# A factorised-interaction network: second C tiles, B by TensorE or by DMA in turn, gathers in threes

## What was changed

Unit 1 and later make B 0 and B 2 by matmul, and B 1 and B 3 by DMA and a ScalarE copy, both of the latter into the second PSUM buffer. ScalarE copies B 3 between the two halves of G. There are two sets of C tiles, used by even and odd units; SyncE issues a unit's C loads ahead of its A loads. GpSimd waits for tile 0 to be stored before it gathers tile 1, and from there pauses after every three gathers in place of six, with a memset of 768 columns in place of 512.

```diff
-PAUSE = 512
+PAUSE = 768
-BURST = 6
+BURST = 3
...
-    return j + 1 if u == 0 else NJ + u
+    return j + 1 if u == 0 else NJ + NJ // 2 * (u - 1) + j // 2 + 1
...
-        C = [sb(f"C{i}", [128, COLS]) for i in range(NI)]
-        B_sb = [sb(f"B_sb{k}", [128, COLS]) for k in range(NJ - 1)]
+        C = [[sb(f"C{e}{i}", [128, COLS]) for i in range(NI)] for e in range(2)]
+        B_odd = [sb(f"B_odd{k}", [128, COLS]) for k in range(NJ // 2)]
...
             for f in range(F):
                 gather(0, f, gathered_part[f // FR])
+            pool.wait_ge(part_stored[NI - 1], 16)
             for t in range(1, TILES):
...
             def load_b(u, k):
-                j = k + 1
+                j = 2 * k + 1
...
             for i in range(NI):
                 load_a(1, i)
-            sp.wait_ge(z_ready, made_x1(0, NI - 1))
             for i in range(NI - 1):
                 load_c(1, i)
...
                 if u == 2:
-                    for k in range(NJ - 1):
+                    for k in range(NJ // 2):
                         load_b(u - 1, k)
                     store_tile(1)
                 if u % 2 == 0:
                     wait_stored(sp, u // 2)
+                sp.wait_ge(z_ready, made_x1(u - 2, NI - 1))
+                for i in range(NI - 1):
+                    load_c(u, i)
                 for i in range(NI):
                     if u >= AS:
                         sp.wait_ge(z_ready, made_x2(u - AS, NP2 - NI + i))
                     load_a(u, i)
-                sp.wait_ge(z_ready, made_x1(u - 1, NI - 1))
-                for i in range(NI - 1):
-                    load_c(u, i)
...
                     if n == 0 and u > 1:
                         turn_x2(u - 1)
+                        make_b(u, 2)
                     cross2(u, n)
                     if n == 0 and u == 1:
                         turn_x2(u - 1)
-                    if n in (2, 5) and u == 0:
-                        make_b(u, n // NI + 2)
+                    if n == 2 and u < 2:
+                        make_b(u, 2)
+                    if n == 5 and u == 0:
+                        make_b(u, 3)
...
             def copy_c(u):
-                act.wait_ge(z_ready, made_x1(u - 1, NI - 1))
+                if u >= 2:
+                    act.wait_ge(z_ready, made_x1(u - 2, NI - 1))
...
             def copy_b(u, k):
                 act.wait_ge(b_in[k], 32 * u)
-                if k > 0:
-                    act.wait_ge(z_ready, made_x2(u, NI * k - 1))
+                if k == 1:
+                    act.wait_ge(z_ready, made_x2(u, NI * 2 - 1))
                 else:
                     act.wait_ge(z_ready, made_x2(u - 1, NP2 - 1))
-                nc.scalar.copy(ps_b[(k + 1) % 2][:, :], B_sb[k][:, :]).then_inc(b_copied, 1)
+                nc.scalar.copy(ps_b[1][:, :], B_odd[k][:, :]).then_inc(b_copied, 1)
...
                 if u > 0:
-                    copy_b(u, 1)
                     copy_x2_rows(u - 1)
-                    copy_b(u, 2)
-                if u == 1:
-                    copy_c(2)
...
                 if u > 0:
-                    for q in range(2):
-                        copy_g(u - 1, q)
+                    copy_g(u - 1, 0)
+                    copy_b(u, 1)
+                    copy_g(u - 1, 1)
+                if u == 1:
+                    copy_c(2)
```

More of the change, by code:

```diff
@@ L135, in cin_tower @@
         A_in = [[sem(f"A_in{a}{i}") for i in range(NI)] for a in range(AS)]
-        C_in = [sem(f"C_in{i}") for i in range(NI)]
-        b_in = [sem(f"b_in{k}") for k in range(NJ - 1)]
+        C_in = [[sem(f"C_in{e}{i}") for i in range(NI - 1)] for e in range(2)]
+        c2_in = sem("c2_in")
+        b_in = [sem(f"b_in{k}") for k in range(NJ // 2)]
         quarters_in = [sem(f"quarters_in{e}") for e in range(2)]
@@ L223, in load_c @@
                 src = rows_of(u, FR * i, HR).rearrange("t f c -> (t f) c").unsqueeze(1)
-                sp.dma_start(C[i][:, :], src.to_broadcast([HR, FR, COLS])).then_inc(C_in[i], 16)
+                sp.dma_start(C[u % 2][i][:, :], src.to_broadcast([HR, FR, COLS])).then_inc(C_in[u % 2][i], 16)
             def load_c2_half(i):
-                half = C[NI - 1][64:128, :] if i == 0 else C[NI - 1][0:64, :]
+                half = C[0][NI - 1][64:128, :] if i == 0 else C[0][NI - 1][0:64, :]
                 src = rows_of(0, FR * i, FR).rearrange("t f c -> (t f) c").unsqueeze(1)
-                sp.dma_start(half, src.to_broadcast([FR, FR, COLS])).then_inc(C_in[NI - 1], 16)
+                sp.dma_start(half, src.to_broadcast([FR, FR, COLS])).then_inc(c2_in, 16)
             def load_b(u, k):
-                j = k + 1
+                j = 2 * k + 1
                 if k == 0:
@@ L237, in load_b @@
                 if u > 1:
-                    sp.wait_ge(b_copied, (NJ - 1) * (u - 2) + k + 1)
+                    sp.wait_ge(b_copied, NJ // 2 * (u - 2) + k + 1)
                 for q in range(2):
                     src = x1_sb[u % 2][H * q + j:H * (q + 1):NJ, :].unsqueeze(1)
-                    sp.dma_start(B_sb[k][:, HALF * q:HALF * (q + 1)], src.to_broadcast([HR, FR, HALF]))\
+                    sp.dma_start(B_odd[k][:, HALF * q:HALF * (q + 1)], src.to_broadcast([HR, FR, HALF]))\
                         .then_inc(b_in[k], 16)
@@ L316, in cross1 @@
                 if i < NI - 1:
-                    dve.wait_ge(C_in[i], 16 * (u + 1))
+                    dve.wait_ge(C_in[u % 2][i], 16 * uses(u))
                 elif u == 0:
-                    dve.wait_ge(C_in[i], 32)
+                    dve.wait_ge(c2_in, 32)
                 else:
@@ L322, in cross1 @@
                 after(dve, z_used, s - ZR + 1)
-                nc.vector.tensor_tensor(Z[s % ZR][:, :], A[u % AS][i][:, :], C[i][:, :], ALU.mult).then_inc(z_ready, 1)
+                nc.vector.tensor_tensor(Z[s % ZR][:, :], A[u % AS][i][:, :], C[u % 2][i][:, :], ALU.mult).then_inc(z_ready, 1)
             def cross2(u, n):
@@ L327, in cross2 @@
                 if i == 0:
-                    if u == 0 or j == 0:
+                    if u == 0 or j % 2 == 0:
                         dve.wait_ge(b_made, made_b(u, j))
                     else:
-                        dve.wait_ge(b_copied, (NJ - 1) * (u - 1) + j)
+                        dve.wait_ge(b_copied, NJ // 2 * (u - 1) + j // 2 + 1)
                 after(dve, z_used, s - ZR + 1)
@@ L541, in copy_c @@
                 for i in range(NI - 1):
-                    act.wait_ge(C_in[i], 16 * (u + 1))
-                act.wait_ge(z_ready, made_x1(u - 1, NI - 1))
-                nc.scalar.copy(C[NI - 1][0:64, :], C[1][64:128, :]).then_inc(c_copied, 1)
-                nc.scalar.copy(C[NI - 1][64:128, :], C[0][0:64, :]).then_inc(c_copied, 1)
+                    act.wait_ge(C_in[u % 2][i], 16 * uses(u))
+                if u >= 2:
+                    act.wait_ge(z_ready, made_x1(u - 2, NI - 1))
+                c = C[u % 2]
+                nc.scalar.copy(c[NI - 1][0:64, :], c[1][64:128, :]).then_inc(c_copied, 1)
+                nc.scalar.copy(c[NI - 1][64:128, :], c[0][0:64, :]).then_inc(c_copied, 1)
             def copy_b(u, k):
                 act.wait_ge(b_in[k], 32 * u)
-                if k > 0:
-                    act.wait_ge(z_ready, made_x2(u, NI * k - 1))
+                if k == 1:
+                    act.wait_ge(z_ready, made_x2(u, NI * 2 - 1))
                 else:
                     act.wait_ge(z_ready, made_x2(u - 1, NP2 - 1))
-                nc.scalar.copy(ps_b[(k + 1) % 2][:, :], B_sb[k][:, :]).then_inc(b_copied, 1)
+                nc.scalar.copy(ps_b[1][:, :], B_odd[k][:, :]).then_inc(b_copied, 1)
             def copy_x2(u):
```

## The computation

```python
e = jnp.stack([tbl_f[ids[:, f]] for f in range(24)], axis=1)      # (1024, 24, 16)
Xk = X0 = e
for W in (W0, W1, W2):                                            # 64 outputs each
    Wr = W.reshape(24, Xk.shape[1], 64)
    Xk = jnp.einsum('bfd,bhd,fho->bod', X0, Xk, Wr)
    outs.append(Xk.sum(axis=2))
h = jnp.concatenate(outs + [dense_ctx], axis=1)
h = jnp.maximum(h @ W_top1 + b_top1, 0.0)
h = jnp.maximum(h @ W_top2 + b_top2, 0.0)
y = h @ W_top3
```

## Where the time went without the edit

| | before |
|---|---|
| median of 3 runs (lowest to highest) | 467.52 us (465.19 to 468.87) |
| the profiled execution, its own time | 462.2 us |
| its span in the profile | 460.4 us |
| granted TensorE clock, mean | 0.911 of full speed |
| TensorE matmul busy | 347.0 us (75%) |
| VectorE busy | 289.0 us (63%) |
| ScalarE busy | 188.7 us (41%) |
| GpSimd busy | 207.7 us (45%) |
| DMA moved | 73.61 MB |

### Its profile

How to read it: one execution, slowest core, us unless ns; L and a number is a source line. 1 busy time by engine, 2 the same in 40 slices (tenths; PEclk the granted TensorE clock), 3 DMA queues, 4 the chain that set the end, 5 groups by cost and what they waited for, 6 DMA issues and landing times.

```text
span 460.4 us, 5818 instructions
## 1 busy us (share of the span) xinstructions
PE 347.0 (75%) x2184; PEld 150.4 (33%) x2184; DVE 289.0 (63%) x277; ACT 188.7 (41%) x337; POOL 207.7 (45%) x224
## 2 busy tenths in 40 slices
PE   0064600299249877989999989989899999999977
PEld 0061200122022312334434433534334345443454
DVE  2011100099157959887998969788869898898600
ACT  1000000205026326637565544647364656745432
POOL 5777777562734636566566756665500000000000
PEclk9997665599759997999999989999989999999989
DMA  3447900007898999899989989998969899540000
GB/s 93 80 103 172 201 10 6 5 4 157 192 230 203 231 260 257 176 235 246 259 163 248 241 175 230 242 243 157 239 158 236 162 243 252 144 136 2 2 1 0
DMA packets 59262, 73.61 MB, mean 160 GB/s; under 512 B 31489, under 2 KB 36609, under 8 KB 59234
## 3 DMA queue, kind: packets, MB, share of 16 engines
q1 hardware_dynamic: 53090, 71.66, 66.8%
q0 software_dynamic: 6144, 1.59, 3.1%
HBM read 48.05 MB, written 1.58 MB: 108 GB/s over the span
## 4 chain that ended last, share of the span: by engine, by line
PE 51%; issue 22%; DVE 10%; DMA 7%; ACT 6%; SPq 2%; another core or an unknown queue 2%; ACTq 0%; DVEq 0%
PE ps_x L356 32%; PE ps_tower L356 8%; DVE Z L333 7%; DMA C<-x_scratch 5%; PE ps_turn L356 4%; PE ps_b L356 4%; DVE Z L323 2%; ACT ps_b L554 1%; DMA x_scratch<-x_rows 1%; ACT G L584 1%; PE ps_turn L409 1%; PE ps_turn L401 1%; SPq L241 1%; PE ps_tower L362 1%
## 5 line engine op out<-in xcount | busy, mean ns | idle before, releaser
L177 POOL DMA_INDIRECT x_rows<-tbl,ids_sb x192 | 192.4, 1002 | 114.0 <-issue 46.2
L333 DVE TENSOR_TENSOR Z<-A,ps_b 128x1024 f32<-128x1024 f32 x192 | 222.4, 1215 | 23.5 <-PE ps_x L356 12.1
L356 PE MATMUL ps_x<-Z,w_sb 128*64 128x512 f32 x768 | 189.3, 614 | 0.7 <-ACT x_sb L559 0.7
L323 DVE TENSOR_TENSOR Z<-A,C 128x1024 f32<-128x1024 f32 x48 | 58.0, 1223 | 75.6 <-DMA C<-x_scratch 40.7
L356 PEld LDWEIGHTS ps_x<-Z,w_sb 128*64 128x64 f32 x768 | 51.5, 141 | 81.6 <-issue 63.8
L554 ACT COPY ps_b<-B_sb 128x1024 f32<-128x1024 f32 x45 | 46.4, 1032 | 39.7 <-DVE Z L333 24.7
L537 ACT COPY x_sb<-ps_x 128x512 f32<-128x512 f32 x16 | 9.5, 592 | 123.7 <-remote 85.2
L356 PE MATMUL ps_x<-Z,w0s_sb 128*64 128x512 f32 x192 | 50.1, 629 | 11.8 <-DVE Z L323 11.8
L571 ACT ACTIVATE x_diag<-ps_turn,mask_sb 128x192 f32<-128x192 f32 x128 | 50.6, 606 | 12.8 <-PE ps_turn L409 9.1
L356 PE MATMUL ps_turn<-x_diag,x_rows 128*64 128x104 f32 x512 | 31.3, 268 | 28.6 <-ACT G L584 25.1
L356 PE MATMUL ps_b<-x_sb,pick_sb 64*128 64x512 f32 x76 | 23.0, 689 | 32.6 <-issue 32.6
(11 more groups left out here) (38 smaller groups left out, 138.2 us busy)
## 6 DMA issues: line engine op xcount, KB each, us to landing
A<-x_scratch SPq DMA_DIRECT2D x48, 512.0 KB
B_sb<-x_sb SPq DMA_DIRECT2D x90, 256.0 KB
C<-x_scratch SPq DMA_DIRECT2D x32, 512.0 KB
x_rows<-tbl,ids_sb POOLq DMA_INDIRECT x192
x_quarters<-x_scratch SPq DMA_DIRECT2D x16, 96.0 KB
x_scratch<-x_rows SPq DMA_DIRECT2D x7, 192.0 KB
w_sb<-w SPq DMA_DIRECT2D x2, 384.0 KB
C<-x_scratch SPq DMA_DIRECT2D x2, 256.0 KB
```

Source lines behind the costliest of these rows:

```text
L177: pool.indirect_dma_start(out=x0_rows[t % 2][:, f * D:(f + 1) * D], out_offset=None, in_=tables[f], in_offset=bass.IndirectOffsetOnAxis(ap ...
L323: nc.vector.tensor_tensor(Z[s % ZR][:, :], A[u % AS][i][:, :], C[i][:, :], ALU.mult).then_inc(z_ready, 1)
L333: nc.vector.tensor_tensor(Z[s % ZR][:, :], A[u % AS][i][:, :], ps_b[j % 2][:, :], ALU.mult)\
L356: return nc.tensor.matmul(out, lhsT, rhs, start=start, stop=stop)
```

## Timing with the edit

The kernel now needs 6.9% less time.

The kernel became faster. The ratio of the times after to before is 0.9315, with a 95% interval of 0.9252 to 0.9378. Ratios here are taken from the faster runs of both kernels, those within 1.5% of the fastest, and so differ a little from the quotients of the medians.

The account below looks back on a forecast made before the run. Waits before the steady part held the gain; in the steady part TensorE was busy 197.85 of 215 us. 467.5 - 27 (start) - 12 (C) + 10 (given back) = 438.5 us, predicted as 439, range 424 to 467.

Parts of the forecast that it names:

- The forecast that the start would be freed: Before unit 0, TensorE's first make_b idles 32.56 us behind ScalarE's copy; about 27 us of that would go.
- How it would be freed: At the start, back-to-back gathers hold ScalarE off; three gathers and a 1.1 us pause let it through once or twice.
- the picture: ScalarE's copy at the start is held while gathers run back to back and gets through in a pause between them.
- The 12 us for C tiles: Units 2 and 3 wait 11.70 and 13.51 us for C; a second set, issued early, takes about 12 of 25 us.
- The 10 us given back: A tile's gathers take 39 us, starting after tile 0's store; the earlier start meets tile 2's gathers, costing about 10 us.
- The steady part counted as even: Over 15 units, 18 us more make_b against 17 us of TensorE idle time, with less DMA and one ScalarE copy fewer.

## Review

### Why the prediction was right, and which of its terms were not

The main cause of the gain is GpSimd's gather stream, and not the second set of C tiles or the B's moved to TensorE. With only the three gather edits (three at a time, the longer pause, the wait for tile 0's store) the kernel before took 435.5 us against 473.4 us, a ratio of 0.9254; with everything but those edits it took 469.1 us, a ratio of 0.995. The full change has 0.9315. Before, TensorE crept from 46.7 us on, through transposes that wait for nothing, and ScalarE's copy of the first cross product, whose input was ready at 56.5 us, started only at 89.05; TensorE's first matmul of unit 0 waited for that copy until 89.78. After, that matmul starts at 50.10 us.

- *The forecast that the start would be freed* (27 us of a wait of 32.56 us) was right in its cause, the gathers, and too small. The start moved by 39.7 us: the 32.56 us wait, and some 7 us more, since TensorE had already been creeping before it. Its last cross product ahead of unit 0 ended at 56.5 us before and at 49.3 us after. I had counted the long idle time alone and not the slowed instructions ahead of it. The timeline of the kernel before:

```profile
51.09 0.37 PE L362 MATMUL ps_tower<-id_sb 128*128 128x128 f32 x1 [1.24 <-issue]
...
52.82 3.67 PE L356 MATMUL ps_x<-Z,w0s_sb 128*64 128x512 f32 x4
```

- *How it would be freed* was wrong. I expected ScalarE to be held and let through in a pause, once or twice 5 us apart, and I counted the wait for tile 0's store among the costs. With that wait alone put into the kernel before, the first matmul of unit 0 came at 49.15 us: the wait frees this start by itself. After the change ScalarE is not held there: its copy starts at 49.38 us while a gather runs from 48.63 to 49.58 us. With three at a time and the longer pause but without the wait the picture did fit: the copy, ready at 54.5 us, let two pauses go by and started at 64.79, 0.09 us into the third. What the shorter runs add to the wait is fewer stalls later: 435.5 us in place of 450.2. Nor is a longer pause what helps. Three at a time with the wait took 435.7 us with the old 0.8 us gap and 435.5 us with the longer one, and six at a time with the wait took 450.2 us with the old gap and 448.3 us with a pause three times as long.
- *The 12 us for C tiles* were over-sized. From the turning of x0 in unit 0, which comes once a unit, to that in unit 3 the kernel before took 83.2 us (189.13 - 105.89), and with all of the change but the gather edits 79.0 us: 4.2 us for C and B together. With the gather edits alone it was 91.6 us and with the full change 86.6 us: 5.0 us. The wait for C became a wait for A, which comes from the same tile: unit 2's first product waits 14.12 us for A.
- *The 10 us given back* had about the right size, 91.6 - 83.2 = 8.4 us over the same three units with the gather edits alone, and named the wrong tile first. The earlier start runs into tile 1's gathers, which now take 36.8 us (39 were forecast), end at 73.90 us and lie on the chain of waits. With the full change unit 2 then takes 31.0 us (99.29 to 130.27) in place of 20.5. Two things share it, and the trace does not divide them: tile 2's last A tile lands just before unit 4's third product at 136.68, which waits 0.60 us for it, and ahead of that the engines are late anyway: ScalarE takes C's copies after a B copy that waits 4.65 us for its DMA, so that VectorE waits 5.23 us, and the two G copies start 2.4 and 3.8 us after TensorE is done. The timeline of the kernel after:

```profile
107.60 1.02 ACT L560 COPY ps_b<-B_odd 128x1024 f32<-128x1024 f32 x1 [4.65 <-DMA B_odd<-x_sb]
...
110.84 1.22 DVE L324 TENSOR_TENSOR Z<-A,C 128x1024 f32<-128x1024 f32 x1 [5.23 <-issue]
...
121.13 0.88 PE L357 MATMUL ps_turn<-x_diag,x_rows 128*64 128x104 f32 x16
...
124.38 0.51 ACT L590 COPY G<-ps_turn 128x416 f32<-128x416 f32 x1 [8.62 <-remote]
...
124.94 0.93 PE L357 MATMUL ps_turn<-x_diag,x_rows 128*64 128x104 f32 x16 [1.21 <-issue]
...
129.62 0.51 ACT L590 COPY G<-ps_turn 128x416 f32<-128x416 f32 x1 [3.81 <-remote]
```

- *The steady part counted as even* held as a sum: from the turning of unit 4 to that of unit 15, 225.5 us before and 226.9 us after. The matmuls for B went from 23.0 to 39.1 us in all, 16.1 us more (18 were forecast). TensorE's idle time did not take them up everywhere. I had set 18 us for 15 units against the 17 us of idle time in a stretch of some ten. From the turning of unit 11 to that of unit 15, where no gathers run any more, the two kernels with the extra matmul (the full change, and the change without its gather edits) took 79.55 us, and the kernel before and the five with gather edits alone took 75.85 to 76.29 us: 0.8 to 0.9 us a unit, most of the 1.15 us that a `make_b` takes. The units from 4 to 11 made up for it, 147.4 us after and 149.7 us before. A unit also lost half a megabyte of DMA and not the 1 MB that I had counted: 73.61 - 65.75 = 7.86 MB over 15 units.

The sum of 439 us came within 1.4% of 433.0 us partly by luck: the start was 13 us too small and C about 7 us too large, and the two errors have opposite signs.

What stays open is how gathers stall the other engines. That GpSimd's stream does it is shown, since its instructions alone were edited. Which path couples them is not: the profile gives "issue" or "remote" for these waits. The share of each of the three edits rests on one to four runs each (the wait alone 450.2 us, shorter runs and the longer pause without it 439.5 us, one run each).

### What to carry to other kernels

When several engines stand at once with their inputs ready and the profile names no releaser, look at what GpSimd is doing at that time, and change only its stream: shorter runs of indirect DMAs, and a wait that keeps them off the busy start, moved this kernel by 7 to 8% (473.4 to 435.5 us in the medians, a ratio of 0.9254). Judge the parts of a bundled change by running each alone; here the parts with the clear arithmetic, the second C set and the B's, were worth 0.5% and the retimed gathers all the rest. When the start of a pipeline moves up by 40 us, ask at once which input comes next: here it was tile 1, whose gathers became the limit.

### What the runs showed of the hardware

A GpSimd stream of gathers (0.95 us each, 0.30 us apart, six in a row) stalled the issue of TensorE, ScalarE and VectorE, instructions without any wait included. In the kernel after with the gather edits taken back, transposes that wait for nothing came 1.4 to 2.8 us apart; with the edits, 16 of them took 3.36 us. In the kernel before, one ScalarE copy stood for 32.6 us with its input ready, and with the wait alone a VectorE product for 19.4 us. DMA was nearly idle in part of this (6% of its engines' time from 62 to 88 us in the kernel before). The Trainium skill, in "SBUF — State Buffer", section "SBUF: two separate sides", says that on the engine side only the port pair that VectorE and GpSimd share causes contention, and that TensorE and ScalarE never wait on anyone there. TensorE and ScalarE stood here, so a port wait of that kind is not what these runs show.

That shared pair does appear, in a smaller effect. The timeline of the kernel before, at 101 us:

```profile
100.98 1.22 DVE L323 TENSOR_TENSOR Z<-A,C 128x1024 f32<-128x1024 f32 x1
101.06 1.96 POOL L177 DMA_INDIRECT x_rows<-tbl,ids_sb  x1 [0.30 <-issue]
102.12 5.74 DVE L333 TENSOR_TENSOR Z<-A,ps_b 128x1024 f32<-128x1024 f32 x5
103.32 0.95 POOL L177 DMA_INDIRECT x_rows<-tbl,ids_sb  x1 [0.30 <-DVE Z L333]
```

A gather that meets VectorE's product of two SBUF tiles (A and C) takes 1.96 us in place of 0.95; beside the product of an SBUF tile with one in PSUM (A and the B in `ps_b`) it keeps its 0.95 us. The Trainium skill, in the same section, says that a VectorE operation with two SBUF inputs and a GpSimd operation that reads SBUF lock each other out of the pair for a whole instruction. By that rule the gather would wait for the end of the product at 102.2 us, and the trace agrees: the 1.96 us are the 1.1 us to that end and 0.8 us, most of a gather. Two more gathers of this trace that met such a product (starting at 41.99 and 46.51 us) also ended 0.8 us after the product did.
